# An earlier load of the first head pair, and no GpSimd drain at the ends of the stages, in a one-core transformer block

## The edit

The stage `qkv` issues the load of the first pair after the fourth store of pass 2, and waits there for the stores of passes 0 and 1; it was issued after all stores of pass 2. The blocks of all six stages are made with `no_gpsimd_drain=True`: those of the routing and expert functions (each used twice), of `qkv` and of attention.

```diff
@@ route @@
-                block = scope.enter_context(nc.Block())
+                block = scope.enter_context(nc.Block(no_gpsimd_drain=True))
@@ qkv @@
-                block = scope.enter_context(nc.Block())
+                block = scope.enter_context(nc.Block(no_gpsimd_drain=True))
...
-                    for i in range(NCH // 2 - 1):
+                    half = NCH // 2 // B
+                    for i in range(half):
                         store(i, 0, ITEMS)
 
+                    store(half, 0, RING)
                     for r in range(RING):
-                        sp.wait_ge(stored[r], 16 * (ITEMS // RING) * (NCH // 2 - 1))
+                        sp.wait_ge(stored[r], 16 * (ITEMS // RING) * half)
                     sp.wait_ge(ones_set, 1)
                     load_parts(sp, 0, hq0, hk0, hd_loaded[0])
-                    store(NCH // 2 - 1, 0, ITEMS)
+                    store(half, RING, ITEMS)
+                    for i in range(half + 1, NCH // 2):
+                        store(i, 0, ITEMS)
```

## The computation

```python
x = x + 0.5 * ffn(layernorm(x))     # 8 experts, top 2, capacity 640 of 4096 tokens, exact gelu
x = x + attn(layernorm(x))          # 2 sequences of 2048, 16 heads of 16, rope on q and k
x = x + 0.5 * ffn(layernorm(x))

# attn
qkv = (x @ w_qkv + b_qkv).reshape(b, n, 3, H, DH).transpose(2, 0, 3, 1, 4)
q, k, v = (qkv[0], qkv[1], qkv[2])
q = jnp.concatenate([q[:, :, :prefix, :], _rope_apply(q[:, :, prefix:, :], sin, cos)], axis=-2)
k = jnp.concatenate([k[:, :, :prefix, :], _rope_apply(k[:, :, prefix:, :], sin, cos)], axis=-2)
attn = jax.nn.softmax(jnp.einsum('bhqd,bhkd->bhqk', q, k) * scale, axis=-1)
out = jnp.einsum('bhqk,bhkd->bhqd', attn, v)
return out.transpose(0, 2, 1, 3).reshape(b, n, c) @ w_proj + b_proj
```

## Baseline

| what | us |
|---|---|
| median of three runs | 2341.17 (2340.52 to 2343.87) |
| the profiled execution: its own time, its span | 2338.97, 2337.1 |
| busy: TensorE, VectorE, ScalarE, GpSimd | 2088.2, 1940.8, 1324.1, 547.9 |
| routing 0: last scatter of GpSimd ends, first DMA issue of experts 0 | 120.06, 127.64 |
| experts 0: last indirect DMA instruction of GpSimd ends, GpSimd's first work in `qkv` | 380.97, 389.82 |
| `qkv`: first and fourth store of pass 2 issued by | 469.21, 479.94 |
| `qkv`: `load_parts` for the first pair issued, from and to | 494.04, 499.38 |
| experts 1: last indirect DMA instruction of GpSimd ends, end of the span | 2331.12, 2337.1 |

### One profiled run, no edit

The page is one execution under the profiler, slowest core; times in us unless marked ns, Lnnn a source line. Parts: engine busy times, 40 slices in busy tenths (PEclk is TensorE's granted clock), DMA queues, the critical chain, the costliest instruction groups (busy, mean ns, idle before and its releaser), DMA issues. The chain is left out here.

```text
span 2337.1 us, 41805 instructions
## 1 busy us (share of the span) xinstructions
PE 2088.2 (89%) x16881; PEld 1172.9 (50%) x16881; DVE 1940.8 (83%) x3710; ACT 1324.1 (57%) x1453; POOL 547.9 (23%) x596
## 2 busy tenths in 40 slices
PE   4569996968999999999999999999999985639998
PEld 3469995533333333333333333333333334539998
DVE  5657774968999999999999999999999916737775
ACT  2323331210777777777777777777777781223332
POOL 5745554861000000000000000000000003635554
PEclk9979998985999999999999999999999997769999
DMA  7624445343000000010010000000001013514442
GB/s 252 221 64 122 120 120 128 135 158 89 6 33 21 23 34 28 16 35 33 9 38 33 13 31 33 24 19 33 30 14 39 9 42 119 174 65 113 112 110 56
DMA packets 99299, 161.01 MB, mean 69 GB/s; under 512 B 15524, under 2 KB 70116, under 8 KB 95972
## 3 DMA queue, kind: packets, MB, share of 16 engines
q1 hardware_dynamic: 78980, 124.35, 15.9%
q0 software_dynamic: 17664, 27.41, 6.0%
q10 hardware_dynamic: 2464, 6.60, 0.7%
HBM read 94.15 MB, written 67.85 MB: 69 GB/s over the span
## 5 line engine op out<-in xcount | busy, mean ns | idle before, releaser
L1387 DVE TENSOR_REDUCE mx<-pM 128x1 f32<-128x512 f32 x2032 | 1275.1, 683 | 43.8 <-PE pM L981 43.1
L1374 ACT ACTIVATE big<-pS 128x1024 f32<-128x1024 f32 x1024 | 1048.9, 1025 | 330.6 <-PE pS L1306 323.3
L1322 PE MATMUL pOv<-big,vh 128*32 128x256 f32 x8192 | 658.4, 393 | 15.8 <-ACT oe L1364 13.0
L981 PE MATMUL pM<-hk,hq 48*128 48x512 f32 x2032 | 590.4, 510 | 11.5 <-DVE mx L1387 3.5
L981 PEld LDWEIGHTS pM<-hk,hq 48*128 48x128 f32 x2032 | 237.8, 187 | 463.3 <-DVE mx L1387 442.0
L1306 PE MATMUL pS<-hq,hk 50*128 50x512 f32 x2048 | 459.7, 404 | 2.3 <-DMA hq<-mt 2.3
L1322 PEld LDWEIGHTS pOv<-big,vh 128*32 128x32 f32 x8192 | 162.7, 108 | 391.8 <-issue 212.2
L1442 POOL CAST mp<-mx 128x16 fp32r<-128x16 f32 x32 | 6.3, 197 | 1296.1 <-DVE mx L1395 1296.1
L871 ACT ACTIVATE hfe<-pHe,b1ce 128x640 f32<-128x640 f32 x128 | 101.9, 796 | 268.3 <-issue 195.7
L1306 PEld LDWEIGHTS pS<-hq,hk 50*128 50x128 f32 x2048 | 224.4, 188 | 19.7 <-issue 19.3
L596 POOL DMA_INDIRECT slots<-rowsr,destr x128 | 128.3, 1002 | 49.1 <-issue 37.6
(11 more groups left out here) (160 smaller groups left out, 2675.8 us busy)
## 6 DMA issues: line engine op xcount, KB each, us to landing
W<-L_ffn_w SPq DMA_DIRECT2D x32, 1024.0 KB, 8.4
XEe<-slots SPq DMA_DIRECT2D x16, 645.0 KB, 4.4
qk_parts<-spl SPq DMA_DIRECT2D x16, 512.0 KB, 2.8
qk_parts<-W SPq DMA_DIRECT2D x16, 512.0 KB, 2.8
hq<-qk_parts SPq DMA_DIRECT2D x32, 256.0 KB
hk<-qk_parts SPq DMA_DIRECT2D x32, 256.0 KB
attn<-oe SPq DMA_DIRECT2D x64, 128.0 KB
slots<-empty ACTq DMA_DIRECT2D x8, 645.0 KB, 10.8
```

The lines of the kernel that those rows point to most:

```text
L981: return nc.tensor.matmul(bank, q[r:r + QROWS, t * P:(t + 1) * P], k[r:r + QROWS, j * CHUNK:(j + 1) * CHUNK], start=True, stop=True)
L1322: ins = nc.tensor.matmul(pO[32 * j:32 * (j + 1), cols], vh[r // 2][:, u, e, :], pt[u % RING][:, g, e, cols], start=(u == 0 and part == 0), ...
L1374: nc.scalar.activation(pt[u % RING][:, g], pS[:, g], ACT.Exp, scale=DH ** -0.5).then_inc(exped, 1)
L1387: nc.vector.tensor_reduce(out=mx4[q][:, s:s + 1], in_=pM[:, bank[s], :], axis=AX.X, op=ALU.max).then_inc(m_reduced, 1)
```

## Expected

The prediction took GpSimd drains behind indirect DMAs and waits for the first pair's load as the removable time. About 10 us from the drains and perhaps 1 from the load gave 2330.5 us, range 2322 to 2340.

## On the chip

The edit saved 0.77% of the run time.

| | before | after |
|---|---|---|
| median, us | 2340.85 (2337.06 to 2343.87, 4 runs) | 2324.03 (2322.82 to 2325.06, 4 runs) |
| profiled execution: time, span, us | 2338.97, 2337.1 | 2324.56, 2322.8 |

The medians lie 16.8 us apart: the changed kernel is faster. The ratio, taken over all runs and not from the medians, is 0.9923, with a 95% interval of 0.9909 to 0.9938, which is 14.5 to 21.3 us.

A forecast was written before the change was run, and what follows sets the result against it.

The forecast's parts named there:

- way to the other side: Stage boundaries: the gap is DMA landing, not drain, and the moved stall adds 4 us; then 2345; slower by over 0.2%: 0.05.
- The drains: Stage ends behind indirect DMAs: about 4 us saved after each routing stage, 1 to 2 at the others, about 10 in sum.
- that rule: Boundaries behind indirect DMAs: roughly 3 us of the gap is landing and barrier and stays without the drain.
- The q/k/v and attention stages give nothing by their drain: Stage ends without indirect DMAs behind GpSimd: the boundary costs little; GpSimd starts at 532.21 after DVE's end at 531.71.
- The load: End of q/k/v: issued 14 us earlier; TensorE idles ahead of the last chunk, maxima start 2 to 4 us later.
- the 1 to 3 us allowed for that: Last chunk of q/k/v: its 11.6 us of TensorE work takes 1 to 3 more at the low clock.
- The clock: If risen by the maxima: they run some 2 us faster, and part of attention's first unit gains up to 5.
- Net of the load: q/k/v and attention together: the earlier load's losses and gains come out near zero, perhaps 1 us saved.

## Afterwards

### Why the prediction of a faster kernel held, and where it fell short

The main cause of the gain is the missing GpSimd drain (the step that a block otherwise adds for GpSimd ahead of its closing barrier) at the four stage ends behind indirect DMAs. In the traced pair those boundaries shrank by 5.44, 3.42, 5.45 and 3.26 us, 17.6 in all, against a measured gain of 16.8 us (2340.85 to 2324.03). With the drains left out and the load where it had been, the ratio to the kernel before was 0.9925 (0.9901 to 0.9950), that of the whole change being 0.9923 (0.9909 to 0.9938); with the load moved alone it was 0.9995 (0.9970 to 1.0020). With the drain put back behind the two routing stages alone, their boundaries grew to 7.79 and 8.99 us again, and those behind the expert stages stayed at 2.60 and 2.58. The forecast's way to the other side, that the gap is the landing of DMAs, is out: in the kernel before, the DMA engines' share was 0.00 from 2069 to 2073 us, inside the gap behind routing.

- **The drains, forecast at 10 us.** The place and the mechanism were right; the term was too small by 7.6 us. The forecast took 3 us of each gap as landing and barrier that would stay, which no run shows; 2.2 us stayed behind the routing stages and 2.54 and 2.72 behind the expert stages. But by that rule the gaps of 7.6 us give 4.6 each and those of 5.96 and 5.98 behind the expert stages 3 each, 15.2 in all. The forecast entered 4 for each of the first two and 1, the low end of its 1 to 2, for each of the others. A drain cost 5.4 us behind routing and 3.3 to 3.4 behind the experts.
- **The q/k/v and attention stages give nothing by their drain.** Held for the q/k/v stage: its maxima and its boundary took 13.74 us before and 13.80 with the drains alone left out, 13.42 with the load alone moved and 13.48 with both. From the start of attention's last output copy to VectorE's first work in routing it was 9.15 us before and 9.21 after.
- **The load, forecast to bring the maxima 2 to 4 us later by moving TensorE's idle time ahead of the last chunk.** The mechanism was right: TensorE was idle for 18.31 us ahead of that chunk, behind ScalarE's copy, which stood behind two splits, the first of which waited 22.54 us for a store queued behind the load. The size was off: counted from the stage's first load issue, the maxima began 6.3 us later. The copy ran 18.7 us later than before in the same count (119.4 for 100.7), where the forecast has 17.5. From the copy to the end of the chunk's matmuls it took 14.5 us for 11.6, the first matmuls at half clock, which is the upper end of the 1 to 3 us allowed for that. The forecast had no term for the 1.2 us that the maxima then waited for VectorE. With the copy put ahead of the two splits, the maxima began 11.6 us sooner than in the changed kernel.
- **The clock, forecast to make the maxima 2 us faster and to give back up to 5 in attention if it has risen by then.** The condition was met and the step on the maxima still failed, because the clock did not stay up: the first pair of matmuls took 0.49 us at the full clock, then the granted clock fell to 0.50, the pairs started every 1.57 us as before, and the stretch was 0.3 us shorter. The price was about right: in the second trace of the same kernel the first pairs started every 1.28 us at the full clock, and over the seven pairs that follow the first that would be 2 us. In attention a gain came, but not by the way named, since the granted clock was 0.50 again from 517 to 580 us. The first unit took 45.9 us in three of four traces with the early load (48.6 in the fourth), and 47.7, 50.4 and 52.2 with the late one. Why the clock rises sooner there is not shown, and with the copy moved as well the unit took 54.0.
- **Net of the load, forecast near zero.** Not contradicted, and in part by luck. Side by side, the changed kernel had the ratio 0.9942 (0.9922 to 0.9962) and the kernel with the late load and no drains 0.9940 (0.9916 to 0.9964), which leaves room for some 5 us either way. In the traced pair the stage lost 6.3 us and attention gave back 6.3; only 1.8 of these are the first unit, which the forecast had in mind.
- **Not foreseen.** The other 4.3 us: in its trace the kernel before lost them late in attention, where the clock fell to 0.5 for about 10 us and did not fall after the change. Two of three traces with the late load have such a loss, none of four with the load early, but also the one with the copy moved on top of that; what brings it about is not shown.

The forecast of 2330.5 us lies 6.5 above the result; 7.6 of the drains' gain is what it lacked, and it counted 1 us of gain for the load.

In a trace with the late load TensorE was busy in every moment from 568 to 588 us, and the granted clock was 0.50, its lower level of 1.2 GHz, all that time; it rose some 2 us later. The Trainium skill, in "TensorE: Matmul & The Clock Gate", Part 1, says that the throttled state is the default and that activity releases it. This case agrees in direction only.

Stores of SyncE that land in 2.8 us as a rule (the median) made ScalarE wait 22.54 us when they stood behind SyncE's load, and in the kernel with the copy moved the four stores behind it released ScalarE some 1.25 us apart, in the order of their issue. The Trainium skill, in "DMA: Bandwidth & Descriptors", section "Queues, rings and completion order", says that SyncE and ScalarE each have one ring on each of the same 16 DMA engines, and that each engine takes the descriptors in ring order. The traces agree.

### What to carry to other kernels

Look at each stage end for time in which no engine and no DMA engine is busy: behind indirect DMAs of GpSimd a drain cost 3.3 to 5.5 us here in the traced pair, and nothing where the stage ended on other work; whoever leaves it out needs the semaphore waits for those DMAs, which this kernel has. When a load moves ahead of stores on the same queue, follow the stores' semaphores: the wait moves to whoever reuses their buffers, and in an engine's program order everything behind that wait moves too. When a sum has a rule for what stays of each gap, put every gap through it. And a stage that becomes 6 us longer need not show in the kernel's time, nor one that becomes shorter by 12, where the time that the clock costs in the next stage differs from trace to trace by as much.

### What the runs showed of the hardware

- The drain behind the same kind of DMA was not a constant: about 5.4 us behind a stage's 64 plain scatters, 3.3 to 3.4 behind a stage's 40 adding ones. In the kernel with the drain put back behind routing alone the two boundaries took 7.79 and 8.99 us, where they took 2.18 and 2.21 without it. What sets its length was not tried.
- TensorE at full busy share can stay at half clock. During attention's first maxima (matmuls over 48 rows, paced by VectorE) the granted clock was 0.50 for some 40 us in the traces of the kernel before and of the changed one, and behind them, over all traces, 8 to some 27 us of scores, maxima and value products passed before it rose.
- In the kernel before and in one with the late load, a wait of 1.2 us of TensorE for VectorE late in attention came just before a fall of the clock that lasted about 10 us or more; the changed kernel had the same wait, 1.18 us, at the same place and kept its clock.
- In the maxima of the q/k/v stage, where TensorE and VectorE wait for each other, a pair of matmuls started every 1.28 us at the full clock and every 1.57 us at half of it.
